# Graph attention: two float16 conversions per head move from ScalarE to VectorE

**Profile.** One profiled execution on the slowest core, in us unless ns is written; L12 is line 12 of the kernel. 1 busy time (PEld: TensorE's weight loads), 2 busy tenths in 40 slices (PEclk: granted clock), 3 DMA queues, 4 the chain that ended last, 5 costly groups with the idle time before them and its releaser, 6 DMA issues.

```text
span 1627.6 us, 34686 instructions
## 1 busy us (share of the span) xinstructions
PE 1467.4 (90%) x14470; PEld 996.3 (61%) x14470; DVE 1177.4 (72%) x1904; ACT 798.7 (49%) x769; POOL 7.8 (0%) x18
## 2 busy tenths in 40 slices
PE   4996777759999999999999999996799999999996
PEld 2543666634444444444444444554799999999996
DVE  4716899988842233478655555777899999999996
ACT  4744766523320000033300000477999999999980
POOL 0010000000000000000000000000000000000000
PEclk8998999979999999999999999998899999999998
DMA  3465544222212001000010000123102312311210
GB/s 91 123 211 224 203 172 180 74 110 93 82 68 81 26 26 27 25 1 0 0 39 26 32 26 26 59 79 118 55 19 73 90 26 67 90 40 52 55 37 19
DMA packets 99461, 115.83 MB, mean 71 GB/s; under 512 B 72605, under 2 KB 72803, under 8 KB 94221
## 3 DMA queue, kind: packets, MB, share of 16 engines
q1 hardware_dynamic: 99072, 112.26, 22.1%
q10 hardware_dynamic: 288, 2.10, 0.3%
HBM read 86.06 MB, written 28.29 MB: 70 GB/s over the span
## 4 chain that ended last, share of the span: by engine, by line
PE 78%; DVE 13%; issue 4%; ACT 3%; DMA 1%; DVEq 0%; POOL 0%; SPq 0%; POOLq 0%; ACTq 0%
PE PS L517 26%; PE PS L1264 25%; PE PS L453 21%; DVE neigh_code L908 3%; DVE arena L883 3%; PE PS L436 2%; DVE rows L1013 2%; PE PS L1165 2%; ACT rows L816 2%; DVE arena L891 1%; DMA rows<-in_adj 1%; DVE arena L1096 1%; PE PS L1227 1%; PE PS L1230 1%; DVE small L1091 0%
## 5 line engine op out<-in xcount | busy, mean ns | idle before, releaser
L1264 PE MATMUL PS<-arena,rows 128*128 128x130 f16 x7744 | 465.1, 225 | 39.1 <-DVE rows L1013 39.1
L1264 PEld LDWEIGHTS PS<-arena,rows 128*128 128x128 fp8e5 x7744 | 462.1, 100 | 42.8 <-DVE rows L1013 29.8
L816 ACT ACTIVATE rows<-arena,small 128x2816 int8<-128x2816 f32 x169 | 430.3, 2632 | 4.2 <-DMA arena<-f_rows 4.2
L517 PE MATMUL PS<-rows,arena 128*128 128x512 f16 x1936 | 421.2, 381 | 5.4 <-DVE rows L360 3.4
L453 PE MATMUL PS<-arena 128*128 128x512 f16 x1584 | 366.2, 382 | 1.3 <-ACT arena L397 1.3
L517 PEld LDWEIGHTS PS<-rows,arena 128*128 128x128 bf16 x1936 | 190.1, 98 | 236.6 <-issue 4.0
L453 PEld LDWEIGHTS PS<-arena 128*128 128x128 f16 x1584 | 147.5, 98 | 153.9 <-issue 5.9
L466 DVE TENSOR_SCALAR arena<-neigh_code 128x2816 bf16 (+1 forms) x44 | 71.6, 1626 | 215.4 <-PE PS L517 215.4
L385 ACT ACTIVATE small<-small 128x1 f32<-128x1 f32 x88 | 18.5, 210 | 418.4 <-DVE small L302 418.4
L1013 DVE SCALAR_TENSOR_TENSOR rows<-rows,small,neigh_code 128x704 int32<-128x704 int32 x176 | 159.3, 942 | 8.3 <-ACT rows L816 4.2
L1016 DVE SCALAR_TENSOR_TENSOR rows<-rows,neigh_code 128x704 int32<-128x704 int32 x176 | 144.5, 882 | 1.5 <-PE PS L1264 1.5
(11 more groups left out here) (163 smaller groups left out, 1199.3 us busy)
## 6 DMA issues: line engine op xcount, KB each, us to landing
rows<-in_adj SPq DMA_DIRECT2D x21, 1354.0 KB, 5.9
arena<-f_rows SPq DMA_DIRECT2D x8, 1408.0 KB, 9.8
self_rows<-arena SPq DMA_DIRECT2D x22, 256.0 KB, 2.0
arena<-self_rows SPq DMA_DIRECT2D x22, 256.0 KB, 2.7
x_rows<-rows SPq DMA_DIRECT2D x22, 256.0 KB, 2.0
arena<-x_rows SPq DMA_DIRECT2D x8, 704.0 KB, 8.1
arena<-in_x SPq DMA_DIRECT2D x21, 256.0 KB, 2.6
rows<-in_x SPq DMA_DIRECT2D x21, 256.0 KB, 2.8
```

The lines of the kernel that those rows point to most:

```text
L517: ins = pe.matmul(PS[:, 6 + s, :], blk[:, s, j, :], Y[:, j, part, :], start=j == 0 and part == 0, stop=j == NT - 1 and part == 1)
L816: act.activation(signs[:, s % SRING, :], frow[h % 2][:, :], ACT.Sign, bias=nf2[:, h, j:j + 1], scale=-1.0).then_inc(S("l_sign"), 1)
L1264: ins = pe.matmul(PS[:, b, :].rearrange("p (s c) -> p s c", s=2)[:, :, c:c + OC], near8[:, unit(h, part, j) % RING, i * P:(i + 1) * P], pi ...
```

**Starting point.**

- time, median of 3: 1624.91 us (1624.56 to 1629.33)
- profiled execution: 1629.36 us, its span 1627.6 us
- TensorE matmul busy: 1467.4 us, 90% of the span
- VectorE (DVE) busy: 1177.4 us, 72%
- ScalarE (ACT) busy: 798.7 us, 49%
- masks x pieces, line 1264: 465.1 us in 7744 matmuls
- signs on ScalarE, line 816: 430.3 us in 169, 2632 ns each

**Task.**

```python
Wh = jnp.einsum('nd,hdo->hno', x, W)
f1 = jnp.einsum('hno,ho->hn', Wh, a1)
f2 = jnp.einsum('hno,ho->hn', Wh, a2)
e = jax.nn.leaky_relu(f1[:, :, None] + f2[:, None, :], negative_slope=ALPHA)
e = jnp.where(adj[None, :, :] > 0, e, NEG_INF)
attention = jax.nn.softmax(e, axis=-1)
h_prime = jnp.einsum('hnm,hmo->hno', attention, Wh)
out = jax.nn.elu(h_prime)
...
x = x + _L3_gnn_ref(h, adj, L3_gnn_W, L3_gnn_a1, L3_gnn_a2)
```

**Change tried.** The two conversions leave ScalarE's program. VectorE does them, with a copy that converts, two steps of `j` after the product and three before the low half.

```diff
@@ ScalarE
-                    if h and j == 6:
-                        act.wait_ge(S("w_xt"), h)
-                        act.activation(xp[:, :, 0, :], SD[:, :, :], ACT.Copy).then_inc(S("w_xhi"), 1)
...
-                    if j == (20 if h else 16):
-                        act.wait_ge(S("w_yt"), h + 1)
-                        act.activation(yp[:, :, 0, :], SD[:, :, :], ACT.Copy).then_inc(S("w_yhi"), 1)
@@ VectorE
+            def high_half(to, done, n, sem):
+                dve.wait_ge(S(done), n)
+                dve.tensor_copy(to[:, :, 0, :], SD[:, :, :]).then_inc(S(sem), 1)
...
+                    if j == 16:
+                        high_half(yp, "w_yt", h + 1, "w_yhi")
...
+                    if j == 12 and h + 1 < H:
+                        high_half(xp, "w_xt", h + 1, "w_xhi")
```

**Forecast.** The last layer's loop over eight heads bounds, VectorE and TensorE taking turns. VectorE's casts add 1.6 to 2.4 us a head, 11.5 to 17 us over seven, the first head returning up to 1 us: 1638 us, range 1632 to 1645.

**Outcome.** The kernel now needs 0.55% more time.

The changed kernel takes 1635.57 us (median of 7 runs, 1632.55 to 1637.35), the kernel before 1625.47 us (7 runs): 10.1 us more by the medians. The ratio, 1.0055 with a 95% interval of 1.0043 to 1.0068, is one of means and makes it 9.0 us (7.0 to 11.1). The profiled execution after took 1633.34 us, its span is 1631.6 us.

The account below looks back on a forecast made before the run.

Parts of the forecast that it names:

- The first head: First of the eight heads: ScalarE paces there, and losing its conversion may give back up to 1 us.
- Where the conversion lies: First half, lines 1091 to 1096, VectorE gapless up to TensorE's mask: all 1.64 us of the cast moves the head's end.
- What the conversion costs: On VectorE: 1.64 us per full-size cast, from the half-size cast's 900 ns and subtractions of 902 and 1639 ns.
- What the clock costs: TensorE's longer stand may cost a little clock in some heads; no size given.
- The other conversion: Next head's cast, in the second half: waits for ring and banks hide it wholly in 60.6 us heads, half in 59.0.
- The rival, ScalarE as the hidden pacer: Loop heads: 2.8 us less on ScalarE each pays for VectorE's casts, about 1623 us; faster 0.03, within 0.3% 0.05.

**Why the prediction was right, and where it was wrong.**

The prediction said 1638 us, 1632 to 1645; the kernel takes 1635.57 us where it took 1625.47. The direction and the place were right. Two sizes were wrong: the conversion was put at twice its time, and the clock at almost nothing. That these two errors nearly cancelled, 5.8 us too much and 5.6 us too little over seven heads, is luck.

**The main cause.** The conversion for the second half's pieces lies in the stretch in which VectorE works without a gap up to the mask that releases TensorE. With it there, TensorE stands idle 2.95 us a head in place of 2.14, 5.7 us over seven heads. Its granted clock falls to 0.50 (1.2 GHz) behind all eight releases in place of four, for about 3 us behind each but the first, which makes 5.6 us more. The first head gave back 1.5 us, where I had allowed up to 1 us. 5.7 + 5.6 - 1.5 is 9.8 us; the medians differ by 10.1 us. With that conversion alone on VectorE the kernel took 1634.08 us. With 32 matmuls whose result nobody reads filling part of each stand, the changed kernel's clock stayed at 1.00 in all heads after the first, and it took 1623.03 us, with VectorE doing the same work. The kernel before took 1624.42 us beside these runs, and 1623.25 us with the same filling: with the clock held, the change costs next to nothing.

**Where the conversion lies: right.** I had said that all of the time of this conversion moves the end of the head, because VectorE works without a gap up to the mask that TensorE waits for. VectorE's gapless stretch ahead of the release grew from 26.2 to 27.0 us, and the stand by the same 0.81 us. With the conversion done in two halves, each as long as the whole, the stretch grew by another 0.80 us, and the kernel took 1643.83 us in place of 1635.57.

**What the conversion costs: wrong by a factor of two.** I took 1.64 us, scaled from a conversion of half the size that took 900 ns, since the half-size subtraction took 902 ns and the full one 1639 ns. The full-size conversion took 899 ns, and it moved TensorE's release by 0.81 us. The step that failed is scaling a duration with the size across 11 and 22 tiles. By the Trainium skill, "VectorE: DVE Perf Modes", section "Mode 2×_2P — use both read ports for one tensor", a copy with one source in SBUF can read the two halves of it at once when the outermost dimension is even, or odd and equal in source and destination. The trace agrees for the even case: 22 tiles took 899 ns, about half of the subtraction's 1639 ns. For 11 tiles, odd and equal as the program writes them, it does not: they took 887 to 902 ns, as long as the subtraction of that size. The source lies contiguous and the destination does not, with 22 tiles as with 11; whether that plays a part, no run shows. The subtraction, with two sources, does scale (902 to 1639 ns), so it was the wrong row to lean on.

**What the clock costs: too small.** I had said that the longer stand may cost a little clock in some heads, and put no number to it; it was 5.6 of the 9.8 us. The row was there: two following heads of the kernel before took 59.0 and 60.6 us at a granted clock of 1.00 and 0.97, with the same work and the same stand. I used the 60.6 us heads only for their slack and did not ask what a change that lengthens each stand would do to the 59.0 us heads. They vanished: with the longer stand the clock fell in every head. Why it falls behind some stands of 2.1 us and not behind others stays open. The Trainium skill, "TensorE: Matmul & The Clock Gate", section "HAM oscillation — how this bites in real kernels", describes a loop whose waits for DMA close the gate in every turn, so that every turn starts at the lower clock. The changed kernel's trace agrees in kind, with a wait for VectorE in place of DMA: the granted clock is at 0.50 within 1 us behind each of the eight releases.

**The other conversion: right that it hides, too careful in the short heads.** I had the conversion for the next head's pieces hidden wholly in the 60.6 us heads and half in the 59.0 us ones. With it alone on VectorE the kernel took 1625.69 us against 1624.42 us, ratio 1.0009 (0.9997 to 1.0020), and its heads still took 59.0 and 60.6 us. VectorE's waits for TensorE fell from 14.7 to 10.9 us over six heads: most of the conversion's time went into them.

**The rival, ScalarE as the hidden pacer: not so in this kernel, but close.** If ScalarE's full time had set the pace, that same kernel, with a conversion less on ScalarE in each head, would have been faster; it was not. With the stands of the kernel before filled by 32 matmuls each, its clock stayed up in the later heads, but they went to 59.60 us and not to 59.0, with ScalarE busy in all of it; it took 1623.25 us. So, as far as these runs show, the relief of ScalarE is worth something only once the clock is held. In the change as made, ScalarE just waits: over six heads 14.6 us for masks that it never waited for before.

**What to carry to other kernels.**

Work moved onto an engine that another one waits for costs its own time there and, if the one that waits is TensorE, perhaps as much again in granted clock behind each wait: look whether equal stretches of the profile differ in clock before pricing a longer stand. Here the place decided more than the amount: of two equal conversions, one cost nothing because waits of VectorE followed it, the other cost about 10 us because none did. No run put the second one elsewhere in its half of the head, so whether it could be hidden too is not shown. Take a duration from a row of the same size and operation; where there is only another size, try whether it scales before multiplying.

**What was not expected of the hardware.**

A conversion of 128x1430 from float32 to float16 took VectorE 899 ns and one of 128x715 took 887 to 902 ns; the smaller piece was not cheaper here.

Stands of the same length were not followed by the same clock. In the kernel before, stands of 2.14 us were followed by a granted clock of 1.00 and 0.50 in turn. With 14 extra matmuls ahead of it in each head of the changed kernel, a stand of 2.15 us was followed by the low clock in every head of 61.4 us (1632.67 us). With 32 of them, a stand of 1.11 us was not followed by it in any head of 59.8 us. What decides between fall and no fall at about 2.1 us stays open; the runs only show that it is not the stand's length alone.
